# Linear attention: the scores of a quad of heads issued as two pairs, each behind one mask

### What does this kernel compute?

```python
q = (q @ fq1_w.T + fq1_b) * (q @ fq2_w.T + fq2_b)
k = (k @ fk1_w.T + fk1_b) * (k @ fk2_w.T + fk2_b)
...
kv = jnp.cumsum(kv, axis=2)
...
inter = jnp.einsum('bhncd,bhnde->bhnce', qc, kv)
s = jnp.einsum('bhncd,bhnmd->bhncm', qc, kc)
s = jnp.where(mask, s, 0.0)
intra = jnp.einsum('bhncm,bhnmd->bhncd', s, vc)
o = (inter + intra).reshape(B, H, L, dk)
o = o * jax.lax.rsqrt(jnp.mean(o * o, axis=-1, keepdims=True) + EPS) * norm_w
o = o.transpose(0, 2, 1, 3).reshape(B, L, D)
return o @ wo.T
```

### Which lines change?

Each quad's scores are issued as two pairs of heads. A pair waits for the mask instruction that last read its two banks, and counts on its own; a mask instruction waits for its own pair.

```diff
             def masks(b, quad):
                 n = QUADS * b + quad
-                dve.wait_ge(s_ps, n + 1)
                 need(dve, pv_ps, n - KEPT + 1)
                 for two in range(2):
+                    dve.wait_ge(s_ps, 2 * n + two + 1)
                     dve.tensor_tensor(s_m[:, n % KEPT, 2 * two:2 * two + 2, :], ps[:, 2 + 2 * two:4 + 2 * two, 0:CAUSAL],
                                       c.tri.unsqueeze(1).broadcast_to((P, 2, CAUSAL)), ALU.mult).then_inc(sm_ready, 1)
...
-                need(pe, sm_ready, 2 * n)
-                groups = [(ps[:, 2 + g, :], slice(ROWS * g, ROWS * (g + 1))) for g in range(4)]
-                for bank, rows in groups:
-                    pe.matmul(bank[:, 0:SEQ], k_map[rows, m, b * SEQ:b * SEQ + P], q_par[rows, par, m, tok], start=True, stop=True)
-                for bank, rows in groups:
-                    mm = pe.matmul(bank[:, SEQ:CAUSAL], k_map[rows, m, late], q_par[rows, par, m, late], start=True, stop=True)
-                mm.then_inc(s_ps, 1)
+                for two in range(2):
+                    need(pe, sm_ready, 2 * (n - 1) + two + 1)
+                    groups = [(ps[:, 2 + g, :], slice(ROWS * g, ROWS * (g + 1))) for g in (2 * two, 2 * two + 1)]
+                    for bank, rows in groups:
+                        pe.matmul(bank[:, 0:SEQ], k_map[rows, m, b * SEQ:b * SEQ + P], q_par[rows, par, m, tok], start=True, stop=True)
+                    for bank, rows in groups:
+                        mm = pe.matmul(bank[:, SEQ:CAUSAL], k_map[rows, m, late], q_par[rows, par, m, late], start=True, stop=True)
+                    mm.then_inc(s_ps, 1)
```

### Where does the old version spend its time?

The page is one execution under the profiler, slowest core; times in us unless marked ns, Lnnn a source line. Parts: engine busy times, 40 slices in busy tenths (PEclk is TensorE's granted clock), DMA queues, the critical chain, the costliest instruction groups (busy, mean ns, idle before and its releaser), DMA issues. The chain is left out here.

```text
span 1029.5 us, 18273 instructions
## 1 busy us (share of the span) xinstructions
PE 938.2 (91%) x7007; PEld 776.6 (75%) x7017; DVE 694.1 (67%) x1172; ACT 461.5 (45%) x1041; POOL 375.6 (36%) x364
## 2 busy tenths in 40 slices
PE   9978999979999999999998899999999779799970
PEld 5655666647888888788886678888899549799960
DVE  3576758874665556475655788777777585788846
ACT  4322445545445454645453455432333334566630
POOL 2002100005576666567762265545444132000005
PEclk9999979999999999999999999999999989899995
DMA  4001000023424333333331111040000137555513
GB/s 183 1 2 32 1 1 2 2 96 118 111 83 129 98 103 100 112 97 104 103 98 36 37 47 46 17 159 1 2 1 1 63 133 263 213 195 197 198 36 117
DMA packets 56886, 85.84 MB, mean 83 GB/s; under 512 B 4961, under 2 KB 47713, under 8 KB 54625
## 3 DMA queue, kind: packets, MB, share of 16 engines
q1 hardware_dynamic: 55264, 80.48, 24.2%
q0 software_dynamic: 1536, 4.20, 1.3%
HBM read 73.65 MB, written 11.01 MB: 82 GB/s over the span
## 5 line engine op out<-in xcount | busy, mean ns | idle before, releaser
L1641 ACT ACTIVATE e_probs<-ps,e_neg_max 128x256 f32<-128x256 f32 (+1 forms) x128 | 52.1, 419 | 125.3 <-DVE e_neg_max L1571 125.3
L1152 DVE TENSOR_TENSOR d_s_m<-ps,d_decay 128x768 f32<-128x768 f32 x64 | 58.3, 952 | 46.9 <-PE ps L1334 46.9
L123 PE MATMUL ps<-xTl,d_wh 128*128 128x512 f32 x192 | 79.6, 415 | 0.6 <-DVE xTl L578 0.5
L123 PE MATMUL ps<-wl_gated,f_wh 128*128 128x256 f32 x240 | 70.2, 292 | 8.1 <-issue 6.0
L123 PE MATMUL ps<-xTh,d_wh 128*128 128x512 f32 x192 | 75.9, 395 | 0.0
L123 PE MATMUL ps<-xTh,d_wl 128*128 128x512 f32 x192 | 75.8, 395 | 0.0
L1247 ACT ACTIVATE d_gated_hi<-d_gated 128x512 fp32r<-128x512 f32 x32 | 20.2, 632 | 115.2 <-DVE d_gated L1158 115.2
L1528 POOL TENSOR_TENSOR e_q_T<-xT 128x512 f32<-128x512 f32 x32 | 41.1, 1285 | 82.1 <-DVE xT L1559 82.1
L123 PE MATMUL ps<-wh_gated,f_wh 128*128 128x256 f32 x240 | 68.4, 285 | 0.0
L123 PE MATMUL ps<-wh_gated,f_wl 128*128 128x256 f32 x240 | 68.3, 285 | 0.0
L1000 POOL TENSOR_TENSOR d_wh<-d_stage,d_nought 128x512 fp32r<-128x512 f32 x32 | 43.0, 1345 | 49.8 <-PE ps L123 29.2
(11 more groups left out here) (368 smaller groups left out, 3059.4 us busy)
## 6 DMA issues: line engine op xcount, KB each, us to landing
f_stage<-in_w_experts SPq DMA_DIRECT2D x15, 1536.0 KB, 6.6
d_decay<-in_decay SPq DMA_DIRECT2D x32, 384.0 KB, 3.6
d_stage<-in_w_decay SPq DMA_DIRECT2D x32, 256.0 KB, 3.1
d_stage<-in_w_decay SPq DMA_DIRECT2D x32, 128.5 KB, 3.6
d_stage_v<-in_w_decay SPq DMA_DIRECT2D x32, 128.0 KB, 2.3
d_stage<-in_w_decay SPq DMA_DIRECT2D x32, 128.0 KB, 2.3
slot_rows<-warm SPq DMA_DIRECT2D x1, 3840.0 KB, 12.9
slot_outs<-f_rows SPq DMA_DIRECT2D x15, 256.0 KB, 2.1
```

Source lines behind the costliest of these rows:

```text
L123: mm = pe.matmul(out, w(k), x(k), start=(n == 0), stop=(n == 3 * len(ks) - 1))
L1152: dve.tensor_tensor(s_m[:, s % 2, 2 * b:2 * b + 2, :], ps[:, 2 + 2 * b:4 + 2 * b, 0:CAUSAL], decay[:], ALU.mult).then_inc(sm_ready, 1)
L1641: ex = act.activation(probs[:, s % KEPT, i, cols], ps[:, 2 + i, cols], ACT.Exp, bias=neg_max[:, s % 4, t, i:i + 1], accum_out=sums[:, s % ...
```

### How long did it take before?

| | |
|---|---|
| times of three runs | 1026.28, 1028.4, 1028.51 us (median 1028.4) |
| the profiled execution | 1031.3 us, span 1029.5 us |
| TensorE matmul busy | 938.2 us (91%) |
| VectorE busy | 694.1 us (67%) |
| ScalarE busy | 461.5 us (45%) |
| GpSimd busy | 375.6 us (36%) |

### What was expected?

It took masks and scores waiting for each other to bound batches 1 to 3, and a busy TensorE the front. Masks -1.8, front +1.4 and clock -0.5 summed to -0.9 us: 1027.5 us predicted, range 1024.8 to 1030.8.

### Faster or slower?

Run time stayed within half a per cent, down by 0.29%.

The changed kernel takes 1025.72 us (median; 1022.57 to 1029.95), the kernel before 1028.41 us (1026.28 to 1032.83): a ratio of 0.9971, with a 95% interval of 0.9960 to 0.9981. That is faster by about 3 us, between 2 and 4. The profiled execution took 1025.96 us, with a span of 1024.2 us.

A forecast was written before the change was run, and what follows sets the result against it.

The forecast's parts named there:

- The masks' idle time: Batches 1 to 3: of some 2 to 3 us of mask idle per batch, 0.6 comes back, 1.8 us in all.
- its two reasons: Batches 1 to 3, why only 0.6 us returns: other TensorE work between quads; one stretch, turn to turn back, in series.
- The front: Batch 0's four quads among projections: no mask is waited for, longer scores are pure cost, 4 x 0.35 = 1.4 us.
- 0.35 us more for each quad: Scores on TensorE: two row groups at a time fill the array worse, 1.2 us a quad instead of 0.87.
- The clock: After TensorE's idle time in batch 1, granted clock 0.83 (52 to 58 us): shorter gaps may spare about 0.5 us.
- The sum: Whole kernel: -1.8 + 1.4 - 0.5 = -0.9 us, less than the spread of the times before; 1027.5 us predicted.
- within 0.2%: Whole kernel: the case that the time changes by no more than 0.2%, given a chance of 0.43.
- faster by over 0.2%: Whole kernel: the case that it gets faster by more than 0.2%, given a chance of 0.32.
- Everything behind the layer was to follow unchanged: Work behind the changed part: expected to follow unchanged, with no term of its own in the sum.

### Why was the prediction right in direction and off in its terms?

The main cause: two waits that shut each other out were opened together. In batches 1 to 3 VectorE's masks waited for a quad's scores and the scores for the masks. With scores and masks both handed over by pairs, the first layer's last addition starts 2.06 us earlier (91.58 instead of 93.64 us). With the pair-wise start of the scores alone it started at 93.57, with that of the masks alone at 93.73: neither half has a gain of its own. The same shows where the granted clock is 1.00 throughout, from batch 2's first mask to the last addition: 32.87 us before, 31.56 with the whole change, 32.80 and 33.05 with either half. The measured gain is about 3 us with an interval of 2 to 4, which holds the 2.06.

- **The masks' idle time: 1.8 us back, 0.6 per batch.** Right in size: the three batches came out 0.75, 0.64 and 0.67 us shorter. (It set out from 2 to 3 us of idle time per batch; the 9.5 us that it read make 3.2.) Of its two reasons the first, other work of TensorE between the quads, holds: 0.48 and 0.65 us of batch 2's idle time are left before masks whose scores stand right behind value products. The second, a series of turn, squares, moments, masks and scale, ends only 0.15 us of idle time there. VectorE is busy for the rest, 9.8 of the turn's 11.06 us.
- **The front: 1.4 us lost, as two row groups at a time fill the array worse.** This is the step that failed. The estimate of 0.35 us more for each quad came from no measured row. It was set for quads that wait for nothing, and there it is zero: batch 1's first mask started at 47.60 instead of 47.62 us. With the pair-wise start of the masks alone, two pairs with no wait between them took 0.88 us against 0.87 for the quad in one piece. The Trainium skill says in "TensorEngine Tiling (Array Packing)", section "Key Properties", that different tiles can load weights and multiply in parallel; the trace agrees, with those 0.88 us. The price exists only where pair two does wait for its mask: 1.46 us for such a quad in batch 2, and there TensorE had waited anyway, 0.52 us ahead of the same quad in the kernel before.
- **The clock: about 0.5 us spared.** It didn't come. After TensorE's waits in batch 1 the granted clock still fell to 0.50, the lower of its levels (1.2 GHz), and earlier: in the windows from 55 to 58 us, where it had been those from 56 to 59. The Trainium skill describes these two levels in "TensorE: Matmul & The Clock Gate", section "What's actually happening", as set by how busy the engine has recently been; the trace agrees, since with five spare matmuls in batch 1's waits the clock stayed at 1.00. That kernel's layer ended at 90.20 us instead of 91.58, so the low clock costs the changed kernel 1.38 us. The kernel before pays about as much, by an estimate from its own batches: batch 1 takes 13.15 us and batch 2, at a clock of 1.00, 11.70. So the cost stayed, instead of shrinking by 0.5.
- **The sum: -0.9 us, most likely within 0.2%.** The forecast of 1027.5 us was 1.8 us above the measured 1025.72, which lies inside the range given (1024.8 to 1030.8). The ratio says 0.29% faster (0.19 to 0.40), so the outcome was "faster by over 0.2%", which had been given 0.32, and not the likeliest. Two wrong terms of opposite sign stood in the sum, 1.4 lost and 0.5 spared; that they partly cancelled was luck. With the front's 1.4 us struck out and nothing spared by the clock, the same sum gives -1.8 us, near the layer's 2.06.
- **What stays open.** Whether the 0.9 us or so between 2.06 and the ratio's 3 us is more than noise. A kernel with the whole change and the layer's end moved to 94.22 us, 0.58 later than before, still came out at 0.9985 (0.9972 to 0.9999) of the kernel before, which leans to a gain elsewhere but doesn't settle it. Everything behind the layer was to follow unchanged. In the profiled executions it didn't: the second layer's softmax took 86.2 us before and 83.8 with the change, where the granted clock was higher. But it also took less, 84.5 us, with the pair-wise start of the masks alone, which gained nothing in the first layer. The changed kernel's own runs go with the clock too, from 1022.57 us at a mean of 0.978 to 1029.95 at 0.969.

### What carries over to other kernels?

When two engines hand the same buffers back and forth, cut the hand-over into parts on both sides at once: here, cutting one side left the time where it was. Ahead of such a cut, ask what the parts cost where nothing waits; two pairs on different row groups of TensorE took 0.88 us there, against 0.87 in one piece. And where waits on TensorE shrink but don't go, look at the granted clock behind them: the fall stayed and cost 1.38 us, and five spare matmuls in the waits kept the clock up.

### What did the runs show of the hardware?

TensorE starts matmuls of different row groups out of the program's order. In the front the changed kernel issues two 256-column products, two of 128 columns, and then the same for the other pair; the timeline of the changed kernel has all entries of the first kind (line 405, two entries to a product) before those of the second (line 407):

```profile
28.88 0.73 PE L405 MATMUL ps<-a_q_par,a_k_map 32*128 32x256 f32 x8
...
29.41 0.41 PE L407 MATMUL ps<-a_q_par,a_k_map 32*128 32x128 f32 x8
```

So pair two's wide products, four of the eight entries of line 405, started before pair one's narrow ones. In the same way the pairs took 0.88 us in the kernel with the pair-wise start of the masks alone, and pair one's mask came no sooner than after a whole quad (1.09 us of idle time against 1.06). With a wait that held pair two back, as in the changed kernel, the idle time was 0.48 us.
